# Gate times up stored in pairs of elements, and normalised rows split before a transfer transposes them

## What was changed

h and the down weights are laid out as `(j b e)` with e = 2: pairs of neighbouring elements stay together. The up and gate weight rows are loaded in the matching order, by twice as many transfers. The block maximum reads pairs; the scaling of h is a tensor_tensor in place, by a table `twice` of inverse scales that one more small VectorE instruction makes (HQ_N goes from 10 to 11). The normalised rows xn are written to PSUM (ps_t), split there into xp (f16, row order), and one transposing transfer per tile makes both xTh and xTl; TensorE's four float32 transposes of a tile go. v32 moves from SBUF to the PSUM bank ps_a. The order of the pieces is changed on every engine, for the first steps and the steady ones.

```diff
-        xn = sb("xn", [P, D])
-        xTh, xTl = sb("xTh", [P, KT, P], F16), sb("xTl", [P, KT, P], F16)
+        xn = ps_t
+        xp = sb("xp", [P, 2, D], F16)
+        xT = sb("xT", [P, 2 * KT, P], F16)
+        xTh, xTl = xT[:, 0:KT, :], xT[:, KT:2 * KT, :]
-        v32 = xn
+        v32 = ps_a
-        hsp = sb("hsp", [P, 2, HB], F16)
+        hsp = sb("hsp", [P, 2, 2 * HB], F16)
...
 def quantise(...):
-                done(nc.vector.tensor_reduce(amax, amax_view, AX.X, ALU.max, apply_absolute_value=True))
+                done(nc.vector.tensor_reduce(amax, amax_view, AX.X if run == 1 else AX.XY, ALU.max,
+                                             apply_absolute_value=True))
...
-                done(nc.vector.scalar_tensor_tensor(v3, src, TIE, over(inv), ALU.mult, ALU.mult))
+                if run == 1:
+                    done(nc.vector.scalar_tensor_tensor(v3, src, TIE, over(inv), ALU.mult, ALU.mult))
+                else:
+                    done(nc.vector.tensor_scalar(twice.rearrange("p (b e) -> p b e", e=run),
+                                                 inv.unsqueeze(2).to_broadcast([P, nb, run]), TIE, None, ALU.mult))
+                    after()
+                    done(nc.vector.tensor_tensor(v3, v3, over(twice), ALU.mult))
...
 # VectorE, the quantiser's view of h for the block maximum
-                        ve, hq_step, HQ_N, L, hq_abs, h_part, h3, h[:, r, :].rearrange("p (j b) -> p b j", j=BLOCK),
-                        h[:, r, :], ha[:, :], hhl[:, :, :], hsc, hsp, HB, hrow)
+                        ve, hq_step, HQ_N, L, hq_abs, h_part, None, h[:, r, :].rearrange("p (j b e) -> p b j e", j=BLOCK // 2, e=2),
+                        h[:, r, :], ha[:, :], hhl[:, :, :], hsc, hsp, HB, 2, hrow)
...
 # SyncE
+                def rows_t():
+                    X = T + 4
+                    if steps_of(X):
+                        sp.wait_ge(xt_lo, X.at(1, 1))
+                        hold()
+                        if (X + -1).begun():
+                            sp.wait_ge(qp_pe, (X + -1).at(1, 1))
+                            hold()
+                        sp.dma_start_transpose(xT[:, :, :], xp[:, :, :].rearrange("p s n -> p (s n)"))\
+                            .then_inc(xt_in, 16)
...
-                    rows = w[2 * c * P:(2 * c + n) * P, :].rearrange("(b t e) k -> t e b k", b=CH[c], t=n)
+                    rows = w[2 * c * P:(2 * c + n) * P, :].rearrange("(b t e j) k -> t j e b k", b=CH[c], t=n, j=2)
                     for t in range(n):
-                        sp.dma_start(y[:, g * n + t, :], rows[t]).then_inc(gu_in[c], 16)
+                        for j in range(2):
+                            sp.dma_start(y[j::2, g * n + t, :], rows[t, j]).then_inc(gu_in[c], 16)
...
 # ScalarE and VectorE, the split
-                        act.activation(xTh[:, :, :], ps_t[:, :].rearrange("p (m r) -> p m r", r=P),
-                                       ACT.Copy, scale=X_FACTOR).then_inc(xt_hi, 1)
+                        act.activation(xp[:, 0, :], xn[:, :], ACT.Copy, scale=X_FACTOR).then_inc(xt_hi, 1)
...
-                        vec.scalar_tensor_tensor(
-                            xTl[:, :, :], ps_t[:, :].rearrange("p (m r) -> p m r", r=P), X_FACTOR,
-                            xTh[:, :, :], ALU.mult, ALU.subtract).then_inc(xt_lo, 1)
+                        vec.scalar_tensor_tensor(xp[:, 1, :], xn[:, :], X_FACTOR, xp[:, 0, :],
+                                                 ALU.mult, ALU.subtract).then_inc(xt_lo, 1)
...
 # TensorE
-                def rows_t():
-                    if steps_of(X):
-                        pe.wait_ge(ln1, X.at(4, 4))
-                        if (X + -1).begun():
-                            pe.wait_ge(xt_lo, (X + -1).at(1, 1))
-                        for m in range(KT):
-                            last = tr(ps_t[:, m * P:(m + 1) * P], xn[:, m * P:(m + 1) * P], ident[:, :])
-                        last.then_inc(xt_pe, 1)
...
 # query projection
-                        pe.wait_ge(xt_lo, Q.at(1, 1))
+                        pe.wait_ge(xt_in, Q.at(16, 16))
...
 # SyncE, order of a steady step
-                    loads(); side(); store(); keys(); queries(); hidden_t(); probs_t(0); probs_t(1)
+                    loads(); keys(); store(); side(); queries(); hidden_t(); probs_t(0); rows_t(); probs_t(1)
                     quantised_t()
...
 # VectorE, order of a steady step
-                    inverse(0); inverse(1); output(); hidden_scales(); inverse(2); attention_low(); h_values()
-                    h_row(); weights(0); rows_in(); weights(1); mult(0); middle(); h_rounding(); mult(1)
-                    h_to_grid(); rows_normal(); h_products(); middle_norm(); mult(2); prob_low(0); values_f32()
-                    normal2(); inverse(3); row_scales(); mult(3); x_values(); mult(4); maxima(0); values_low()
-                    x_rounding(); context_low(); prob_low(1); weights(2); x_to_grid(); maxima(1); weights(3)
-                    rows_low(); mult(5); x_products(); maxima(2); maxima(3)
+                    inverse(0); inverse(1); output(); hidden_scales(); h_values(); attention_low(); h_row()
+                    rows_in(); h_rounding(); weights(0); mult(0); mult(1); weights(1); h_to_grid()
+                    rows_normal(); weights(2); h_products(); middle(); middle_norm(); prob_low(0); weights(3)
+                    mult(2); inverse(2); normal2(); mult(3); rows_low(); inverse(3); row_scales(); maxima(0)
+                    values_f32(); x_values(); maxima(1); mult(4); x_rounding(); prob_low(1); x_to_grid()
+                    context_low(); x_products(); values_low(); mult(5); maxima(2); maxima(3)
...
 # TensorE, order of a steady step
-                    query_projection(); attend(0); attend(1); attend(2); weights(0); weights(1); attend(3)
-                    f1(0); output_projection(); f1(1); f1(2); keys_values(); context_t(); rows_t(); f1(3)
-                    f1(4); scores(0); f1(5); weights(2); scores(1); down(0, 0, 4); scores(2); down(1, 4, 8)
-                    scores(3); weights(3); down(2, 8, IT)
+                    query_projection(); attend(0); attend(1); attend(2); attend(3); f1(0); f1(1); weights(0)
+                    output_projection(); f1(2); weights(1); context_t(); f1(3); keys_values(); scores(0)
+                    scores(1); f1(4); f1(5); scores(2); down(0, 0, 4); weights(2); down(1, 4, 8); scores(3)
+                    down(2, 8, IT); weights(3)
```

More of the change, by code:

```diff
@@ L283, in program @@
         held = sem("held")
-        XQ_N, HQ_N = 7, 10
+        XQ_N, HQ_N = 7, 11
         PARTS = 5
@@ L292, in program, with quantise @@
         d_banks = [y[:, :].bitcast(F16).rearrange("p (m r) -> p m r", r=P) for y in (ps_d, ps_f[1], ps_f[0])]
-        def quantise(ve, step, n, T, absolute, parted, src, amax_view, v, a, hilo, sc, sp, nb, row):
+        def quantise(ve, step, n, T, absolute, parted, src, amax_view, v, a, hilo, sc, sp, nb, run, row):
             amax, scale, inv = (sc[:, i, :] for i in range(3))
+            twice = sc[:, 4:6, :].rearrange("p i b -> p (i b)")
             k = [0]
@@ L309, in over @@
             def over(s):
-                return s.unsqueeze(1).to_broadcast([P, BLOCK, nb])
-            v3, a3 = (y.rearrange("p (j b) -> p j b", j=BLOCK) for y in (v, a))
-            both = hilo.rearrange("p s (j b) -> p s j b", j=BLOCK)
+                return s.unsqueeze(1).to_broadcast([P, rows_, run * nb])
+            rows_ = BLOCK // run
+            v3, a3 = (y.rearrange("p (j b) -> p j b", j=rows_) for y in (v, a))
+            both = hilo.rearrange("p s (j b) -> p s j b", j=rows_)
             grid3 = both[:, 1, :, :]
             def scales():
-                done(nc.vector.tensor_reduce(amax, amax_view, AX.X, ALU.max, apply_absolute_value=True))
+                done(nc.vector.tensor_reduce(amax, amax_view, AX.X if run == 1 else AX.XY, ALU.max,
+                                             apply_absolute_value=True))
                 after()
@@ L345, in products @@
                 ve.wait_ge(parted, T.at(PARTS, PARTS))
-                done(nc.vector.tensor_tensor(both, grid3.unsqueeze(1).to_broadcast([P, 2, BLOCK, nb]),
-                                             sp[:, :, :].unsqueeze(2).to_broadcast([P, 2, BLOCK, nb]), ALU.mult))
+                done(nc.vector.tensor_tensor(both, grid3.unsqueeze(1).to_broadcast([P, 2, rows_, run * nb]),
+                                             sp[:, :, :].unsqueeze(2).to_broadcast([P, 2, rows_, run * nb]),
+                                             ALU.mult))
                 assert k[0] == n, (k[0], n)
             return scales, values, parts, rounding, to_grid, products
-        V_DONE = 4
+        XV_DONE, HV_DONE = 4, 5
         def xq_args(src):
             return (src.rearrange("p (b j) -> p j b", j=BLOCK), src.rearrange("p (b j) -> p b j", j=BLOCK),
-                    xv[:, :], xa[:, :], xhl[:, :, :], xsc, xsp, XB, None)
```

(73 more changed lines are left out.)

67 lines of the change are left out of this document (29 added, 38 removed).

## The program it belongs to

```python
def fp4_quant_dequant(x):                    # blocks of 16 along the last dimension
    xb = x.reshape(shape[:-1] + (shape[-1] // 16, 16))
    scale = jnp.maximum(jnp.max(jnp.abs(xb), axis=-1, keepdims=True) / 6.0, 1e-12)
    idx = jnp.searchsorted(_MID, jnp.abs(xb / scale))
    return (_GRID[idx] * jnp.sign(xb / scale) * scale).reshape(shape)

def fp4_linear(x, w):
    return jnp.einsum('bsk,nk->bsn', fp4_quant_dequant(x), fp4_quant_dequant(w))

def ffn(x, w_gate, w_up, w_down):            # 512 -> 1408 -> 512
    h = jax.nn.silu(fp4_linear(x, w_gate)) * fp4_linear(x, w_up)
    return fp4_linear(h, w_down)

# xattn: q = x wq + b, k and v from ctx, 16 heads of 32, masked softmax, times group_prob, wo
x = x + jnp.tanh(g_xattn[0]) * xattn(layernorm(x), ctx, ctx, fside, mask, wq, wk, wv, wo)
x = x + jnp.tanh(g_ffn[0]) * ffn(layernorm(x), w_gate, w_up, w_down)
```

## Baseline

| | before |
|---|---|
| runs | 2246.22, 2249.22, 2251.38 us |
| profiled execution, its span | 2251.02 us, 2249.2 us |
| PE, DVE busy over the span | 89%, 92% |
| ACT, POOL busy over the span | 57%, 62% |
| packets of queue q1, share of 16 engines | 49.0% |
| row normalisation of the feed-forward, 64 of them | first starts at 204.5 us, last at 2178.2 us |
| transposing transfer xqT<-xhl (128 x 1024 f16) | 64 times, median 3.1 us from issue to landing |
| longest waits of PE in steady steps, 400 to 2100 us | 25.5 us for DVE h L1068, 13.1 us for the transfer ha<-hhl |

### Its profile

The page is one execution under the profiler, slowest core; times in us unless marked ns, Lnnn a source line. Parts: engine busy times, 40 slices in busy tenths (PEclk is TensorE's granted clock), DMA queues, the critical chain, the costliest instruction groups (busy, mean ns, idle before and its releaser), DMA issues.

```text
span 2249.2 us, 47873 instructions
## 1 busy us (share of the span) xinstructions
PE 1999.8 (89%) x16200; PEld 1136.9 (51%) x16200; DVE 2077.5 (92%) x4858; ACT 1279.4 (57%) x3430; POOL 1389.9 (62%) x1505
## 2 busy tenths in 40 slices
PE   0245899999999999999999999999999999999995
PEld 0234555555555555555555555555555555555442
DVE  6988899999999999999999999999999999999984
ACT  2456656665566555665566656565656656566520
POOL 2333576676766667666766667666676666766621
PEclk9956999999999999999999999999999999999997
DMA  7012445555555545555555545556454555545531
GB/s 254 14 33 50 88 101 96 110 111 101 99 102 106 118 89 103 104 111 102 101 101 105 120 94 102 100 111 115 95 110 90 117 110 101 101 98 105 99 64 35
DMA packets 700933, 222.98 MB, mean 99 GB/s; under 512 B 676752, under 2 KB 676752, under 8 KB 700688
## 3 DMA queue, kind: packets, MB, share of 16 engines
q1 hardware_dynamic: 700688, 219.93, 49.0%
HBM read 41.95 MB, written 16.78 MB: 26 GB/s over the span
## 4 chain that ended last, share of the span: by engine, by line
PE 46%; DVE 21%; SPq 12%; issue 6%; DMA 5%; POOL 2%; ACT 1%; DVEq 0%; POOLq 0%; ACTq 0%
PE ps_d L1262 7%; PE ps_d L1264 7%; PE ps_d L1263 7%; SPq L498 6%; PE ps_f L1262 6%; PE ps_f L1263 6%; PE ps_f L1264 6%; DMA ha<-hhl 5%; SPq L512 5%; DVE hsc L317 4%; PE ps_s L1357 2%; DVE h L325 1%; DVE h L1068 1%; DVE hhl L346 1%; DVE xn L1107 1%
## 5 line engine op out<-in xcount | busy, mean ns | idle before, releaser
L1262 PE MATMUL ps_f<-WGU,xqT 128*128 128x512 f16 (+1 forms) x1536 | 557.2, 363 | 36.1 <-DVE h L1068 35.8
L1263 PE MATMUL ps_f<-WGU,xqT 128*128 128x512 f16 (+1 forms) x1536 | 556.0, 362 | 0.0
L1264 PE MATMUL ps_f<-WGU,xqT 128*128 128x512 f16 (+1 forms) x1536 | 555.9, 362 | 0.0
L737 ACT ACTIVATE sg<-ps_f,un 128x256 f32<-128x256 f32 (+1 forms) x384 | 174.5, 454 | 594.8 <-PE ps_f L1264 594.0
L595 POOL TENSOR_TENSOR se<-se,gp 128x480 f32<-128x480 f32 x256 | 353.7, 1382 | 212.5 <-ACT se L769 212.5
L769 ACT ACTIVATE se<-se,nmax 128x120 f32<-128x120 f32 x1024 | 389.9, 382 | 64.1 <-DVE nmax L1089 63.1
L599 POOL TENSOR_TENSOR se<-se,rden 128x480 f32<-128x480 f32 x256 | 253.6, 991 | 234.6 <-DVE rden L1119 224.3
L1262 PE MATMUL ps_d<-WD,ha 128*128 128x512 f16 x704 | 268.2, 381 | 33.7 <-DMA ha<-hhl 33.6
L1263 PE MATMUL ps_d<-WD,ha 128*128 128x512 f16 x704 | 267.4, 380 | 0.0
L1264 PE MATMUL ps_d<-WD,ha 128*128 128x512 f16 x704 | 267.3, 380 | 0.0
L1262 PEld LDWEIGHTS ps_f<-WGU,xqT 128*128 128x128 f16 x1536 | 150.2, 98 | 195.3 <-DVE h L1068 52.3
(11 more groups left out here) (177 smaller groups left out, 4588.0 us busy)
## 6 DMA issues: line engine op xcount, KB each, us to landing
xin<-in_x SPq DMA_DIRECT2D x64, 256.0 KB, 3.0
qs<-qhi SPq DMA_DIRECT2D x512, 32.0 KB, 1.9
out_rows<-x SPq DMA_DIRECT2D x64, 256.0 KB, 2.7
qs<-qlo SPq DMA_DIRECT2D x256, 32.0 KB, 1.9
cx<-in_ctx SPq DMA_DIRECT2D x16, 240.0 KB, 3.5
mraw<-in_mask_BxSxS_ik SPq DMA_DIRECT2D x64, 60.0 KB, 2.6
gp<-in_fside_BxSxS SPq DMA_DIRECT2D x64, 60.0 KB, 2.8
ks<-khi SPq DMA_DIRECT2D x128, 30.0 KB, 1.9
```

Of the source, the lines that this page charges most:

```text
L737: act.activation(sg[:, c % 2, 0:w], ps_f[c % 2][:, 0:w], ACT.Silu, scale=un[:, 4:5])\
L1262: mm(out_, a[0], b[0], start=first, stop=False)
L1263: mm(out_, a[0], b[1], start=False, stop=False)
L1264: return mm(out_, a[1], b[0], start=False, stop=last)
```

## Timing with the edit

Slower: a run takes 2.3% more time than it did.

The changed kernel takes 2302.39 us (median of 4 runs, 2294.76 to 2302.56) against 2250.3 us for the kernel before on the same chip: 1.0226 times, 95% interval 1.0201 to 1.0251. It is slower, and outside the predicted range.

What follows compares the result with a forecast made beforehand. With DVE at 28.4 to 29.1 us of work, PE was to bound a tile, which could lose about 1.4 of 31.3 us (0.9 idle, 0.5 work). Expected 1.0 us, about 62 us in 62 steps: 2187 us, range 2155 to 2228.

Steps and rivals of the forecast that it cites:

- VectorE's saving: DVE in a steady tile: cheaper block maximum less added table and PSUM write, net 1.0 to 1.7 us less work.
- Taking this saving off the time of the tile: Steady tile: PE becomes the bound, at most about 1.4 us of 31.3 can go; 1.0 us expected.
- On TensorE the work: PE in a steady tile: the four transposes go, 0.5 us by start times, leaving 29.9 us plus remaining waits.
- The write of the rows to PSUM: DVE in a steady tile: writing xn to PSUM may cost 0.1 us.
- The start: Before the steady steps: twice as many weight transfers and new orders, taken as unchanged within 10 us.
- The rival: SyncE's in-order queue: new transpose delays it, PE waits 1 us more for hT each tile; about 2275 us, slower 0.09.

## Afterwards

### Why the prediction was wrong

The prediction was 2187 us, faster with a chance of 0.87; the kernel takes 2302 us, 115 more. Two steps failed. The sum had no term for the new order of the work in the steady steps, and this is the main cause of the slower kernel: with every operation of the change kept and the orders of before put back the kernel takes 2258 us, 44 of the 52 us less. And the sum took 1.0 us a tile, 62 us in all, off for the cheaper operations. They bring 0.16 us a tile, which is less than the later start costs, so even in the orders of before the kernel is 71 us above the forecast.

**VectorE's saving was sized rightly in the orders of before.** The block maximum was to fall from 3.62 to between 1.6 and 2.2 us, and fell to 1.62. With the pairs alone VectorE's work falls by 1.25 us a tile, inside the forecast 1.0 to 1.7; in the changed kernel only by 0.4 (30.05 to 29.68), since the write to PSUM costs more than was forecast and POOL holds up more of its instructions. The Trainium skill says on its page "SBUF — State Buffer", in the section "Door 1: The DMA port swizzle", that reads of a 16-byte line need at least two hits to run at full rate. The trace agrees: reads 88 elements apart took 3.62 us, reads of pairs 1.62, as contiguous ones do.

**Taking this saving off the time of the tile was the first step that failed.** The prediction let VectorE's work shrink in place, named TensorE as the next bound, and gave 1.0 us a tile. With the pairs alone in the kernel before, a tile takes 31.39 us, exactly as without them. VectorE goes through its list in order, and behind the hidden row's maximum stands the split of the attention, which needs TensorE's query projection and attention and ScalarE's copy. Before, the long maximum covered that time. Now VectorE waits there, 61.9 us in 54 waits, 1.15 us each. The 0.9 us a tile that TensorE stood idle were to be won, and its idle time stays (0.91 and 0.87 us): its waits for VectorE's multiplications and for the transposed hidden row are 24.6 and 15.1 us between 400 and 2100 us, where they were 25.5 and 13.1. That the wait for the copy swallows the saving is read from the traces and was not tested by a run that moved the split alone. On TensorE the work was sized about rightly, and again it did not pay: its work falls by 0.42 us a tile when the transposes go (0.5 forecast), its idle time rises by 0.27, and the tile is 0.16 us shorter, with pairs and transfer together.

**The collisions with POOL were left out.** In the changed kernel the scale of 88 values, taken as unchanged, takes 0.60 us on the mean, where it took 0.22, and POOL's reciprocal deviation takes 1.62 us where it took 0.64. The Trainium skill, page "SBUF — State Buffer", section "SBUF: two separate sides", says that VectorE and GpSimd share one pair of ports, that a GpSimd instruction and a VectorE instruction in a two-port mode, or with two inputs in SBUF when the GpSimd one reads SBUF, can't use it together, that the one which comes first holds it for its whole instruction, and that the other blocks. The trace agrees: with the pairs alone, one of these instructions of VectorE began 0.06 us behind an instruction of POOL, took 0.99 us in place of 0.21, and ended 0.06 us behind it. These collisions are not shown to set the time. With the scores and VectorE's maxima moved back in the changed kernel the scale is at 0.22 us again, and the kernel takes 2357 us. With the reciprocal deviation made on POOL ahead of the hidden row's scale parts, VectorE's wait for it (32.8 us) is gone, and the kernel takes 2388 us.

**The write of the rows to PSUM was sized too low.** It was to cost 0.1 us more and costs 0.28: all 64 of these instructions take 0.80 to 0.82 us, where they took 0.53 to 0.55 to SBUF. That is no collision, since it is the same in every tile.

**The new orders of the steady steps had no term in the sum, and they are the largest part of the loss.** In the changed kernel TensorE comes to the first two groups of scores before the fifth gate and up product, and the 12 transfers that lay out the queries (24 with the keys, once in a batch), at 0.64 us each to issue, have not all landed. TensorE's waits for them grow from 7.0 to 66.5 us, and between 400 and 2100 us from 0.7 to 47.8, nearly all in the step with the keys. In the step looked at, TensorE waits 3.69 us and then runs at a granted clock of 0.61 for 6.6 us, with matmuls 0.43 us apart in place of 0.22; there are 72 us of half clock between 300 and 2100 us, and none before. More idle time (1.61 us a tile, where the same operations in the orders of before have 1.18) and more time for the same work (30.57 us in place of 30.06) are the loss over the tiles. It was tested: this one feature, the earlier scores with their maxima, put into the old orders, turns 2258 into 2313 us, with a tile of 32.17 us where the changed kernel has 32.18. But the two kernels lose it in different shares, with 38 us of half clock there and 72 in the changed kernel, and it is not shown to be the only feature of the new orders that costs time. With the scores moved back in the changed kernel, on TensorE alone or with VectorE's maxima too, the time rose to 2318 and 2357 us, because other waits took their place.

**The start was to stay within 10 us.** It is 10.7 us later, and 14.4 us with the pairs alone and 13.4 us with all operations in the old orders. SyncE issues 44 weight transfers in place of 22 and is done at 73.1 us, not 45.0, and VectorE's block maxima wait for the data. No run changed this alone; in every kernel with the pairs the start is later by 10.7 to 14.4 us.

**The rival named the right queue and the wrong transfer.** It said that SyncE's queue would delay the transposed hidden row by the new transposing transfer. TensorE's waits for that row fell (33.6 to 19.3 us, and 13.1 to 1.0 between 400 and 2100 us), and with the transfer in the old orders the kernel is no slower than without it (2258 against 2260 us). What SyncE delays are the query transfers, in the step with the keys.

### What to carry to other kernels

Where in-order engines hand work to each other around a loop, shorten an instruction only after looking at what stands behind it in its engine's list: if that is a wait for another engine which the long instruction just covered, the gain can stay there, as the 1.25 us a tile did here. Read the waits and the time from tile to tile, not the sum of busy time, and take means over many tiles: a single one here showed 6.92 us for a path of 6.53 on the mean. When a change comes with new orders, put the old orders back in a run of its own before judging the operations, and look for the consumer that moved ahead of its serially issued transfers. Taking one such move back in a list in which the rest has moved too can cost as much again (16 and 55 us here).

### What was not expected of the hardware

- The cost of a wait on TensorE is more than its length: 3.69 us of waiting were followed by 6.6 us with a granted clock of 0.61, and matmuls of 512 columns went from 0.22 to 0.43 us apart. TensorE's work on the same operations was 30.06 us a tile at a mean clock of 1.000, 30.57 at 0.980 and 31.23 at 0.964.
- A VectorE instruction on 88 values takes 0.21 us alone, and 0.99 us when it meets a POOL instruction of 0.99 us that began just before it.
- A VectorE normalisation of 128x512 f32 values takes 0.54 us when it writes to SBUF and 0.81 us when it writes to PSUM, in each of 64 tiles.
- Halving a weight transfer does not shorten its issue: 22 of 256 KB took SyncE from 16.65 to 45.04 us, 1.29 us each, and 44 of 128 KB from 16.88 to 73.10 us, 1.28 us each.
